# Handing the second half of an expert layer's sums to the attention that follows it

## The chip, the cores and the metric

The kernel runs on one core of one Trainium2 chip. The metric is the device time of one execution, in microseconds (us). Engines are named as the profile names them: PE multiplies matrices (PEld is its weight load), DVE and ACT work elementwise, POOL is the general engine that also issues the indirect DMAs, SP issues the plain DMAs.

## The reference, cut to what matters

The input is 8 batches of 375 frames with 23 features; a first layer makes it 8 batches of 371 tokens with 128 channels, called h. Then four times: `h = h + attention(layernorm(h))` and `h = h + experts(layernorm(h))`. The four attentions differ: L0A is a recurrent delta rule, L1A a windowed softmax attention, L2A a softmax attention in which batch b takes its keys and values from batch b+4 (and b+4 from b), L3A a linear attention. The expert layers, L0F to L3F, route each token to 2 of 16 (L0F) or 8 experts:

```python
_, idx = top_k(scores, 2);  w = weights of the two
out = sum over the two of  w[j] * expert[idx[j]](x)      # L0F and L3F add a shared expert
```

## The kernel before

All of h stays in on-chip memory as 8 x 3 tiles of 128 tokens (the third has 115). One function per layer emits one program for each engine; engines meet by semaphores. Between two layers `next_phase` (L128) is a barrier: PE, ACT and DVE report to POOL, POOL clears every semaphore of the layers one by one (L136, L137) and then lets all go on. `h_done` counts finished batches, and a layer starts when it stands at 8 more than the layer before.

`routed_experts` (L691) treats the batches in two groups of 4, that is 12 tiles each (GT). Tokens are normalised, routed, and their rows scattered by POOL to DRAM in the order of the experts (L1202, two indirect DMAs per tile). Each block of 128 rows has one expert as its owner. SP loads blocks of 4 (L1226) and stores their results to `routed_y` (L1233). For item i the loop on PE (L881) turns a block around (`turn_block`, L816), reads the owner of the next item from memory into a register (`owner_of`, L782, called in L885), multiplies by that expert's first weights (`project`, L825), turns the hidden layer (`turn_hidden`, L846) and multiplies by the second weights (`output`, L854). L0F has 78 blocks and runs its 24 shared-expert tiles before and after them; their expert is known when the program is written. DVE's loop (L1170) also reads an owner in L0F and L1F, just ahead of `hidden` (L1075).

When the blocks of a group are stored, POOL gathers for each of its tiles the two result rows of every token (L1212, two indirect DMAs per tile, into one of GSLOTS = 4 slots), and DVE's `combine` (L1116) adds them to h with their weights (L1121, L1123). The 12 tiles of the first group are combined inside the block loop (L1183 to L1185); those of the second group come after it (L1188), and only when the last of them is done does the layer report its batches and go into the barrier.

The attentions work batch by batch. For each batch DVE computes mean and variance (`ln_stats`), POOL the power of -0.5 (`ln_power`, L216), DVE normalises (`ln_apply`, L223), PE transposes and ACT copies. In `window_attention` POOL also adds the output bias to the batch's h (L1627) ahead of the next `ln_power`. `linear_attention` and `window_attention` are written out over the batches; `crossed_attention` is a hardware loop over 4 pairs (b, b+4), whose DVE program per pair is `maxima`, `finish` for one batch, then the same for the other.

Of the kernel before, what the change touches and what calls it, by code (L numbers as in the profile page):

```python
# [7 lines left out]

# [13 lines left out]
P = 128  # L22
B, L = 8, 371
D = 128
# [10 lines left out]
XSLOTS, YSLOTS, GSLOTS = 4, 3, 4  # L35
# [12 lines left out]

UNROLLED = (L3A, L1A, )
# [24 lines left out]
class Core:  # L74


    def __init__(self, nc, ctx, W, out):
# [34 lines left out]
        self.scattered, self.gathered = [self.sem(f"scattered{j}") for j in range(2)], [self.sem(f"gathered{j}") for j in range(GSLOTS)]  # L112
        self.tables, self.zeroed = self.sem("tables"), self.sem("zeroed")
# [577 lines left out]
def routed_experts(k, pos, layer):  # L691
# [8 lines left out]
    swiglu, relu, silu = kind == "swiglu5", kind == "relu", kind == "silu"  # L700
    NB = (2 * GT_TOKENS + (P - 1) * E) // P
# [26 lines left out]
    yb, got = k.carve([P, YSLOTS, 4, D]), k.carve([P, GSLOTS, 2, D])  # L728
# [4 lines left out]
    wk, ex, wts = k.carve([P, GT, 4]), k.carve([P, GT, 2]), k.carve([P, 2, GT, 2])  # L733
    above, nb, sums, ci, ce = k.carve([P, E, GT]), k.carve([P, E]), k.carve([P, E, E]), k.carve([P, E]), k.carve([P, E])
    rank, place, at = k.carve([P, GT, E]), k.carve([P, GT, 2]), k.carve([P, 2, GT, 2]).bitcast(U32)
# [18 lines left out]
    h_turned, hT_ready, y, y_out, combined = s("h_turned"), s("hT_ready"), s("y"), s("y_out"), s("combined")  # L754
# [17 lines left out]

    def is_block(i):
        return ITEMS[i][0] == "block"

# [193 lines left out]
    def dve(eng):  # L969
# [8 lines left out]
        def statistics(gr):  # L978
            if gr:
                eng.wait_ge(stats, 2)  # L980
            for t in range(GT):
                m = eng.bn_stats(st[:, t, :], k.h[:, gr * GT + t, :])
# [8 lines left out]
        def normalise(gr):  # L991
            eng.wait_ge(rstd, gr + 1)
            for t in range(GT):
                m = eng.tensor_scalar(xn[:, gr, t, :], k.h[:, gr * GT + t, :], mv[:, gr, t, 0:1], rs[:, gr, t:t + 1],
                                      ALU.subtract, ALU.mult)
# [101 lines left out]
        def evict(i, e):  # L1097
# [13 lines left out]
            else:  # L1111
                t = ITEMS[i][1]
                r = ROWS[t % T3]
                eng.tensor_tensor(k.h[0:r, t, :], k.h[0:r, t, :], out[0:r], ALU.add).then_inc(y_out, 1)

        def combine(t):  # L1116
            r, gr = ROWS[t % T3], t // GT
            slot = t % GSLOTS
            eng.wait_ge(k.gathered[slot], 32 * (passes * (2 * GT // GSLOTS) + t // GSLOTS + 1))
            w = wts[0:r, gr, t % GT]  # L1120
            eng.scalar_tensor_tensor(got[0:r, slot, 0, :], got[0:r, slot, 0, :], w[:, 0:1], k.h[0:r, t, :], ALU.mult, ALU.add).then_inc(combined, 1)  # L1121
            eng.wait_ge(combined, 2 * t + 1)
            eng.scalar_tensor_tensor(k.h[0:r, t, :], got[0:r, slot, 1, :], w[:, 1:2], got[0:r, slot, 0, :], ALU.mult, ALU.add).then_inc(combined, 1)  # L1123
            if t % T3 == 2:
                eng.wait_ge(combined, 2 * t + 2)
                eng.sem_inc(k.h_done, 1)

        def limit(ins):
            ins.then_inc(limits, 1)
# [39 lines left out]
        experts_of, waiting = {}, list(range(2 * GT))  # L1169
        for i in range(-LEAD, n + 1):  # L1170
            if 0 <= i + LEAD < n:
                j = i + LEAD
                experts_of[j] = E if not is_block(j) else owner_of(eng, j) if bias else 0
                hidden(j, experts_of[j])
# [6 lines left out]
            if 0 <= i - 1 < n and not (swiglu and is_block(i - 1)):  # L1181
                evict(i - 1, experts_of.pop(i - 1, E))
            gone = i - first - NB - 8  # L1183
            if waiting[0] < GT and gone >= 0 and gone % (3 if swiglu else 2) == 0 and waiting[0] < gone // (3 if swiglu else 2) + 1:
                combine(waiting.pop(0))  # L1185
        if shared:
            eng.wait_ge(y_out, 2 * GT if swiglu else n)
        for t in waiting:  # L1188
            combine(t)

    def pool(eng):
# [12 lines left out]
        for t in range(2 * GT):  # L1204
            gr, r, slot = t // GT, ROWS[t % T3], t % GSLOTS
            if t % GT == 0:
# [1415 lines left out]
```

## Time and profile before

| | us |
|---|---|
| median of 3 runs | 2811.44 (2808.69 to 2817.70) |
| the profiled execution | 2816.16 |
| its span (first to last instruction) | 2814.6 |
| PE busy | 2155.3 (77%), mean granted clock 0.854 |
| DVE, ACT, POOL busy | 1349.4, 919.6, 655.9 |

A row of a timeline gives start, duration, engine, line, operation, tiles and, in brackets, how long the engine had been idle and what released it ("issue": nothing that the profile shows). A row of windows gives a stretch, its length, and for each engine busy time and (xcount), then PEclk, the granted TensorE clock as a share of full speed (0.50 is 1.2 GHz, 1.00 is 2.4 GHz), the DMA engines' busy share and GB/s. A row of waits gives engine, tile, line, what it waited for, and the total in us, the number of times and the longest.

### The profile page before, as it was taken

How to read it: one execution, taken by the hardware profiler on the slowest of the kernel's cores; microseconds unless marked ns; L12 is line 12 of the kernel's file. 1: busy time of each engine (PE TensorE's matmuls, PEld its weight loads, DVE VectorE, ACT ScalarE, POOL GpSimd, SP SyncE). 2: the span in 40 equal slices, each digit the busy share in tenths (PEclk: the TensorE clock that was granted, in tenths of full speed). 3: DMA queues.
4: the chain of work that ended last, by engine and by line, in shares of the span. 5: the costliest groups of instructions: out<-in, count | busy, mean ns of one | idle time of the engine just before them, and what ended most of it. 6: DMA issues, size and time to landing. Idle time of an engine off the chain costs nothing.

```text
span 2814.6 us, 67114 instructions
## 1 busy us (share of the span) xinstructions
PE 2155.3 (77%) x24308; PEld 1629.2 (58%) x24308; DVE 1349.4 (48%) x4126; ACT 919.6 (33%) x2268; POOL 655.9 (23%) x647
## 2 busy tenths in 40 slices
PE   4888888888888885688373991889889489926795
PEld 2777777777777774555253771444444356614785
DVE  4556466556556464666564353332332423425444
ACT  3333433434333432255230330322322034413252
POOL 1112112112112121523324333000000341241634
PEclk6899999999999997666585995999999589968798
DMA  8000000000000001223130222000000021100232
GB/s 253 2 2 3 4 2 4 2 3 3 3 3 3 3 2 52 78 74 83 34 127 29 75 74 79 0 1 0 0 0 0 16 66 51 48 25 1 60 97 70
DMA packets 115710, 101.00 MB, mean 36 GB/s; under 512 B 15113, under 2 KB 106401, under 8 KB 114145
## 3 DMA queue, kind: packets, MB, share of 16 engines
q1 hardware_dynamic: 99010, 72.19, 8.4%
q0 software_dynamic: 16384, 24.47, 3.1%
q8 instruction: 214, 3.51, 0.5%
q14 instruction: 102, 0.84, 0.1%
HBM read 55.29 MB, written 41.20 MB: 34 GB/s over the span
## 4 chain that ended last, share of the span: by engine, by line
PE 48%; issue 22%; DVE 10%; POOL 9%; ACT 3%; DMA 2%; POOLq 1%; DVEq 1%; ACTq 0%; SPq 0%
PE psum L843 8%; PE psum L864 6%; PE psum L1714 5%; PE psum L1694 4%; PE psum L2045 4%; POOL routed_x L1202 3%; PE psum L851 3%; PE psum L1948 3%; PE psum L1723 2%; POOL scratch L1212 2%; PE psum L840 2%; POOL scratch L2428 1%; PE psum L823 1%; POOLq L136 1%; DMA scratch<-routed_y,scratch 1%
## 5 line engine op out<-in xcount | busy, mean ns | idle before, releaser
L1948 PE MATMUL psum<-w_l 64*64 64x64 f32 (+1 forms) x13824 | 495.5, 225 | 74.4 <-DVE w_l L2382 29.1
L1948 PEld LDWEIGHTS psum<-w_l 64*64 64x64 f32 x13824 | 458.6, 137 | 122.8 <-issue 103.6
L1212 POOL DMA_INDIRECT scratch<-routed_y,scratch x192 | 197.9, 1031 | 469.4 <-DMA routed_y<-scratch 308.2
L843 PE MATMUL psum<-w_l,scratch 128*128 x620 | 252.8, 523 | 0.8 <-ACT scratch L908 0.6
L864 PE MATMUL psum<-w_l,scratch 128*128 (+3 forms) x1540 | 246.2, 292 | 0.0
L1202 POOL DMA_INDIRECT routed_x<-scratch x192 | 201.3, 1048 | 150.6 <-DVE scratch L1042 93.3
L864 PEld LDWEIGHTS psum<-w_l,scratch 128*128 128x128 f32 (+1 forms) x1540 | 212.6, 204 | 7.5 <-ACT scratch L936 0.4
L1066 DVE TENSOR_TENSOR scratch<-scratch,psum 128x256 f32<-128x256 f32 (+1 forms) x148 | 78.8, 533 | 240.0 <-ACT scratch L923 240.0
L2215 ACT COPY w_l<-psum 128x512 f32<-128x512 f32 (+1 forms) x240 | 130.0, 542 | 182.2 <-PE psum L1948 181.8
L2045 PE MATMUL psum<-scratch 128*128 128x128 f32 x768 | 123.8, 338 | 58.6 <-issue 24.2
L851 PEld LDWEIGHTS psum<-ident,scratch 128*128 128x128 f32 (+1 forms) x770 | 102.7, 144 | 106.6 <-issue 62.9
L1767 ACT ACTIVATE scratch<-psum 128x742 f32<-128x742 f32 (+1 forms) x96 | 75.7, 788 | 269.2 <-PE psum L1714 269.2
L851 PE MATMUL psum<-ident,scratch 128*128 128x128 f32 (+1 forms) x770 | 148.5, 290 | 10.8 <-DVE scratch L1095 9.7
L2045 PEld LDWEIGHTS psum<-scratch 128*128 128x128 f32 x768 | 120.6, 251 | 60.3 <-issue 60.3
L216 POOL TENSOR_TENSOR ln_rs<-ln_ve,neghalf 128x3 f32<-128x3 f32 x34 | 29.0, 854 | 495.8 <-DVE ln_ve L212 495.8
L1714 PE MATMUL psum<-scratch 128*128 128x371 f32 (+1 forms) x384 | 142.9, 498 | 0.0
L1694 PE MATMUL psum<-scratch 128*128 128x371 f32 x384 | 130.6, 501 | 15.4 <-ACT scratch L1754 14.6
L233 PE MATMUL psum<-ident,xn 128*128 128x128 f32 x102 | 19.2, 302 | 159.0 <-DVE xn L223 153.2
L2421 POOL TENSOR_TENSOR scratch<-scratch,w_l 128x512 f32<-128x512 f32 x25 | 26.3, 1052 | 491.7 <-DVE scratch L2262 491.7
L843 PEld LDWEIGHTS psum<-w_l,scratch 128*128 128x128 f32 x620 | 104.8, 193 | 40.9 <-issue 34.8
L823 PE MATMUL psum<-ident,scratch 128*128 128x128 f32 x264 | 82.2, 311 | 57.1 <-DMA scratch<-routed_x 56.1
L923 ACT ACTIVATE scratch<-psum 128x256 f32<-128x256 f32 (+1 forms) x148 | 70.2, 475 | 166.5 <-PE psum L843 166.5
(318 smaller groups left out, 3896.7 us busy)
## 6 DMA issues: line engine op xcount, KB each, us to landing
scratch<-routed_x SPq DMA_DIRECT2D x60, 256.0 KB, 3.2
routed_y<-scratch SPq DMA_DIRECT2D x60, 256.0 KB, 2.4
routed_x<-zeros SPq DMA_DIRECT2D x1, 4992.0 KB, 21.1
routed_y<-zeros SPq DMA_DIRECT2D x1, 4992.0 KB, 38.1
w_l<-in_l1f_w SPq DMA_DIRECT2D x2, 2048.0 KB, 13.6
w_l<-in_l2f_w SPq DMA_DIRECT2D x1, 4096.0 KB, 17.9
routed_x<-scratch POOLq DMA_INDIRECT x192, 2.3
scratch<-routed_y,scratch POOLq DMA_INDIRECT x192, 2.5
```

The costliest lines, as they stand in the source:

```text
L823: eng.transpose(ps[:, 0, 0:P], xs[:, ld % XSLOTS, c % NB % 4, :], k.ident[:]).then_inc(xs_turned, 1)
L843: m = eng.matmul(ps[:, hid_bank(i, p), 0:F], x, w[:, p * F:(p + 1) * F], start=True, stop=True)
L851: m = eng.transpose(ps[0:R, 5, f * P:(f + 1) * P], h1[:, i % 2, f * R:(f + 1) * R], k.ident[:])
L864: m = eng.matmul(ps[:, 6 + i % 2, 0:D], hT[:, i % 2, f, :], of(w2, e)[:, :, f, :].rearrange("p a d -> p (a d)"), start=f == 0, stop=f == F ...
L1066: eng.tensor_tensor(h1[:, i % 2, :], gated[:, i % 2, :], ps[:, hid_bank(i, 1), 0:F], ALU.mult).then_inc(h1_ready, 1)
L1202: eng.indirect_dma_start(k.xs_dram, bass.IndirectOffsetOnAxis(at[0:r, gr, t, c:c + 1], 0), xn[0:r, gr, t, :], None).then_inc(k.scattered[g ...
L1212: eng.indirect_dma_start(got[0:r, slot, c, :], None, k.y_dram, bass.IndirectOffsetOnAxis(at[0:r, gr, t % GT, c:c + 1], 0)).then_inc(k.gath ...
L1694: m = eng.matmul(ps[:, j, 0:L], q[:, half, g, t * P:(t + 1) * P], kT[:, 1 - half, 4 * g + j, 0:L], start=True, stop=True)
L1714: m = eng.matmul(ps[0:ROWS[t], j, 0:L], kT[:, 1 - half, 4 * g + j, t * P:t * P + ROWS[t]], qm[:, g, 0:L], start=True, stop=True)
L1948: m = eng.matmul(out(p)[h], lhsT(p)[h], rhs(p)[h], start=start, stop=stop)
L2045: i = eng.matmul(wide(bank)[:, p, :], both[:, x, p, :], diagonals[:, x, p, :], start=True, stop=True)
L2215: eng.copy(XX[:, x, j:], squares(x)[:, j:]).then_inc(xt_copied, 1)
```

## The change

1. Where an attention follows at once (after L0F, L1F and L2F, not after L3F), the gathers and combines of the second group are no longer done in the expert layer. The layer ends when its results are stored and the first group is combined; it then counts the four batches as done, though their h is not final. The buffers `got`, `wts`, `at` and the semaphore `combined` no longer belong to one layer, and GSLOTS goes from 4 to 6. `k.tail` hands `gather_rows` and `combine` to the next function.
2. In `linear_attention` and `window_attention` POOL issues the 6 gathers of a late batch in each of the first four batches, and DVE does its 6 sums one batch later. In `linear_attention` the statistics of a batch stand at the end of DVE's loop body, as in `window_attention`.
3. `crossed_attention` is written out instead of a hardware loop. POOL issues 12 gathers after the second and 12 after the third `ln_power`; DVE does 12 sums after each of the first two `finish`. So that the first pairs are final, the expert layer ahead of it takes its tiles in the order 0, 4, 1, 5, 2, 6, 3, 7.
4. PE and DVE read the owner of the next item one step earlier: PE right after `project` and ahead of `turn_hidden`, DVE after `evict` and ahead of the combine.

```diff
-XSLOTS, YSLOTS, GSLOTS = 4, 3, 4
+XSLOTS, YSLOTS, GSLOTS = 4, 3, 6
+    hands_on = pos + 1 < len(k.active)
+    order = PAIRED if hands_on and k.active[pos + 1] == L2A else tuple(range(B))
...
+    def combine(eng, t):
+        r, gr = ROWS[t % T3], t // GT
+        slot = t % GSLOTS
+        eng.wait_ge(k.gathered[slot], 32 * (passes * (2 * GT // GSLOTS) + t // GSLOTS + 1))
+        w, h = wts[0:r, gr, t % GT], k.h[0:r, row_of(t), :]
+        eng.scalar_tensor_tensor(got[0:r, slot, 0, :], got[0:r, slot, 0, :], w[:, 0:1], h, ALU.mult, ALU.add).then_inc(combined, 1)
+        eng.wait_ge(combined, combined_before + 2 * t + 1)
+        eng.scalar_tensor_tensor(h, got[0:r, slot, 1, :], w[:, 1:2], got[0:r, slot, 0, :], ALU.mult, ALU.add).then_inc(combined, 1)
+
+    def gather_rows(eng, t):
+        gr, r, slot = t // GT, ROWS[t % T3], t % GSLOTS
+        if passes or t >= GSLOTS:
+            eng.wait_ge(combined, combined_before + 2 * (t - GSLOTS + 1))
+        for c in range(2):
+            eng.indirect_dma_start(got[0:r, slot, c, :], None, k.y_dram, bass.IndirectOffsetOnAxis(at[0:r, gr, t % GT, c:c + 1], 0)
+                                   ).then_inc(k.gathered[slot], 16)
...
             if 0 <= i + LEAD < n:                                  # routed_experts, PE
-                experts_of[i + LEAD] = owner_of(eng, i + LEAD) if is_block(i + LEAD) else E
                 project(i + LEAD, experts_of[i + LEAD])
+            if 0 <= i + LEAD + 1 < n:
+                experts_of[i + LEAD + 1] = owner_of(eng, i + LEAD + 1) if is_block(i + LEAD + 1) else E
             if 0 <= i < n:
                 turn_hidden(i)
...
         for t in waiting:                                          # routed_experts, DVE
-            combine(t)
+            if t < GT or not hands_on:
+                finish(t)
+        if hands_on:
+            eng.sem_inc(k.h_done, GB)
...
+        for gr in range(2):                                        # routed_experts, POOL
+            for j in range(YSLOTS):
+                eng.wait_ge(stored[j], 16 * len([ld for ld in range(per * (gr + 1)) if ld % YSLOTS == j]))
+            if gr == 0 or not hands_on:
+                for t in range(gr * GT, (gr + 1) * GT):
+                    gather_rows(eng, t)
...
+            if tail and 1 <= b <= GB:                              # linear_ and window_attention, DVE
+                for t in range(T3):
+                    tail.combine(eng, GT + (b - 1) * T3 + t)
+            if b + 2 < B:
+                k.ln_stats(eng, pos, b + 2, b % 2)
...
+            if tail and b < GB:                                    # linear_ and window_attention, POOL
+                for t in range(T3):
+                    tail.gather(eng, GT + b * T3 + t)
             k.ln_power(eng, pos, b + 2, b % 2)
...
+            if tail and b >= GB:                                   # window_attention, POOL, ahead of the bias
+                eng.wait_ge(k.combined, tail.before + 2 * (GT + (b - GB + 1) * T3))
...
-        with eng.Fori(0, B // 2) as i:                             # crossed_attention, every engine
+        for i in range(B // 2):
...
             finish(i, 0)                                           # crossed_attention, DVE
+            if tail and i == 0:
+                combine_batch(0)
+                combine_batch(1)
             maxima(i, 1)
             finish(i, 1)
+            if tail and i == 0:
+                combine_batch(2)
+                combine_batch(3)
...
+            for half in range(2):                                  # crossed_attention, POOL
+                k.ln_power(eng, pos, 2 * i + 1 + half, 1 - half)
+                if tail and i == 0:
+                    for t in range(2 * T3):
+                        tail.gather(eng, GT + 2 * half * T3 + t)
```

## Rows read from the trace of the kernel before

**Rows 1.** Windows: PE, PEld, DVE, ACT, POOL, clock, DMA; end of L1F.
```profile
1699.60:1734.30 34.70, 0.00 (x0) 0.00 (x0) 8.52 (x24) 0.00 (x0) 24.68 (x24) 0.50 0.16 44
```
**Rows 2.** Timeline of DVE and POOL at the ends of L0F, L1F, L2F.
```profile
1370.17 0.29 DVE L1114 TENSOR_TENSOR h<-h,psum 115x128 f32<-115x128 f32 x1 [0.39 <-PE psum L864]
...
1395.23 0.35 DVE L1123 SCALAR_TENSOR_TENSOR h<-scratch 115x128 f32<-115x128 f32 x1
...
1699.69 0.95 POOL L1212 DMA_INDIRECT scratch<-routed_y,scratch  x1 [17.90 <-DMA routed_y<-scratch]
...
1733.92 0.35 DVE L1123 SCALAR_TENSOR_TENSOR h<-scratch 115x128 f32<-115x128 f32 x1
...
2467.23 0.95 POOL L1212 DMA_INDIRECT scratch<-routed_y,scratch  x1 [23.51 <-DMA routed_y<-scratch]
...
2501.52 0.35 DVE L1123 SCALAR_TENSOR_TENSOR h<-scratch 115x128 f32<-115x128 f32 x1
```
**Rows 3.** Waits in L0F's block loop, 1187 to 1349.
```profile
PEld psum L840 <- issue: 45.2, 77, 1.2
...
DVE scratch L1075 <- PE psum L840: 38.5, 66, 1.3
```
**Rows 4.** Windows, DVE line 1075 alone (one per item): 10 shared tiles, then blocks.
```profile
1174.28:1187.00 12.72, 3.57 (x10) 0.75 0.17 49
1187.00:1348.70 161.70, 28.38 (x79) 0.62 0.28 80
```
**Rows 5.** Timeline of DVE: two blocks of L0F that follow closely.
```profile
1246.62 0.36 DVE L1075 TENSOR_TENSOR scratch<-psum,w_l 128x192 f32<-128x192 f32 x1 [0.40 <-PE psum L840]
...
1248.29 0.36 DVE L1075 TENSOR_TENSOR scratch<-psum,w_l 128x192 f32<-128x192 f32 x1 [0.31 <-PE psum L840]
```
**Rows 6.** Windows, POOL line 1212 alone: beside L0F's shared tiles; alone in L1F.
```profile
1357.10:1367.40 10.30, 8.05 (x8) 0.71 0.16 44
1710.20:1718.20 8.00, 6.16 (x6) 0.50 0.17 48
```
**Rows 7.** Timeline of POOL in L1A.
```profile
1423.22 0.87 POOL L216 TENSOR_TENSOR ln_rs<-ln_ve,neghalf 128x3 f32<-128x3 f32 x1 [9.30 <-DVE ln_ve L212]
...
1430.66 1.28 POOL L1627 TENSOR_TENSOR scratch<-h,l1a_out_b 128x128 f32<-128x128 f32 x3
1436.45 0.86 POOL L216 TENSOR_TENSOR ln_rs<-ln_ve,neghalf 128x3 f32<-128x3 f32 x1 [4.51 <-DVE ln_ve L212]
```
**Rows 8.** Timeline of DVE: two combines that wait for nothing.
```profile
1370.50 0.35 DVE L1121 SCALAR_TENSOR_TENSOR scratch<-scratch,h 128x128 f32<-128x128 f32 x1
...
1371.15 0.35 DVE L1121 SCALAR_TENSOR_TENSOR scratch<-scratch,h 128x128 f32<-128x128 f32 x1
```
**Rows 9.** Timeline of POOL in L3A.
```profile
2539.72 0.85 POOL L216 TENSOR_TENSOR ln_rs<-ln_ve,neghalf 128x3 f32<-128x3 f32 x1 [5.74 <-DVE ln_ve L212]
```
**Rows 10.** Timeline of PE and ACT in L2A, after the first two `finish`.
```profile
1825.68 1.51 PE L1694 MATMUL psum<-scratch 128*128 128x371 f32 x4 [0.20 <-DVE scratch L1802]
...
1872.82 0.55 PE L233 MATMUL psum<-ident,xn 128*128 128x128 f32 x3 [1.65 <-DVE xn L223]
...
1874.60 0.48 ACT L240 COPY xT<-psum 128x384 f32<-128x384 f32 x1
```
**Rows 11.** Windows: L0F at either clock, L1A's start and middle; columns as in rows 1.
```profile
1245.00:1250.00 5.00, 3.29 (x16) 1.85 (x14) 3.65 (x15) 2.74 (x12) 0.00 (x0) 1.00 0.22 60
1255.00:1260.00 5.00, 4.71 (x16) 3.10 (x15) 3.44 (x15) 2.57 (x11) 0.00 (x0) 0.50 0.00 0
1410.00:1416.00 6.00, 3.92 (x8) 1.83 (x8) 2.30 (x13) 0.96 (x2) 2.41 (x5) 0.50 1.08 393
1429.00:1436.00 7.00, 6.37 (x43) 4.94 (x41) 5.93 (x22) 2.91 (x9) 2.10 (x4) 1.00 0.11 44
```
**Rows 12.** Windows: L1F's block loop; columns as in rows 1.
```profile
1550.00:1696.00 146.00, 145.79 (x924) 110.66 (x925) 66.90 (x145) 52.91 (x123) 44.40 (x43) 0.98 0.25 69
```

More of the change, by code:

```diff
@@ L9 @@
+from collections import namedtuple
 from contextlib import ExitStack
@@ L47 @@
 }
+PAIRED = tuple(x for i in range(GB) for x in (i, i + GB))
+Tail = namedtuple("Tail", "gather combine before")
 UNROLLED = (L3A, L1A, )
@@ L771, in routed_experts, with row_of @@
     last_of = lambda ld: LOADS[ld][0] * NB + 4 * LOADS[ld][1] + LOADS[ld][2] - 1
+    def row_of(t):
+        return order[t // T3] * T3 + t % T3
     def is_block(i):
@@ L1113, in evict, with finish @@
                 r = ROWS[t % T3]
[L1114 to L1123, printed above, removed]
+                h = k.h[0:r, row_of(t), :]
+                eng.tensor_tensor(h, h, out[0:r], ALU.add).then_inc(y_out, 1)
+        def finish(t):
+            combine(eng, t)
             if t % T3 == 2:
-                eng.wait_ge(combined, 2 * t + 2)
+                eng.wait_ge(combined, combined_before + 2 * t + 2)
                 eng.sem_inc(k.h_done, 1)
-        def limit(ins):
-            ins.then_inc(limits, 1)
         eng.wait_ge(k.h_done, 8 * (pos + 1))
@@ L1168, in dve @@
         eng.wait_ge(assigned, 2)
-        experts_of, waiting = {}, list(range(2 * GT))
+        experts_of, waiting = {0: E if not is_block(0) else owner_of(eng, 0) if bias else 0}, list(range(2 * GT))
         for i in range(-LEAD, n + 1):
             if 0 <= i + LEAD < n:
-                j = i + LEAD
-                experts_of[j] = E if not is_block(j) else owner_of(eng, j) if bias else 0
-                hidden(j, experts_of[j])
+                hidden(i + LEAD, experts_of[i + LEAD])
             if swiglu and 0 <= i + 1 < n:
@@ L1182, in dve @@
                 evict(i - 1, experts_of.pop(i - 1, E))
+            if 0 <= i + LEAD + 1 < n:
+                experts_of[i + LEAD + 1] = E if not is_block(i + LEAD + 1) else owner_of(eng, i + LEAD + 1) if bias else 0
             gone = i - first - NB - 8
             if waiting[0] < GT and gone >= 0 and gone % (3 if swiglu else 2) == 0 and waiting[0] < gone // (3 if swiglu else 2) + 1:
-                combine(waiting.pop(0))
+                finish(waiting.pop(0))
         if shared:
@@ L1423, in pool @@
         eng.tensor_tensor(rs, ve, k.neghalf[:, 0:4], ALU.pow).then_inc(rstd, 1)
[L1424 to L1425 removed]
+        k.ln_power(eng, pos, 1, 1)
+        for b in range(B - 2):
+            if tail and b < GB:
+                for t in range(T3):
+                    tail.gather(eng, GT + b * T3 + t)
+            k.ln_power(eng, pos, b + 2, b % 2)
     return dict(pe=pe, act=act, dve=dve, pool=pool)
@@ L1609, in dve @@
                 copy_values(b)
+            if tail and 1 <= b <= GB:
+                for t in range(T3):
+                    tail.combine(eng, GT + (b - 1) * T3 + t)
             if b + 2 < B:
@@ L1628, in pool @@
             m.then_inc(biased, 1)
+            if tail and b < GB:
+                for t in range(T3):
+                    tail.gather(eng, GT + b * T3 + t)
             if b + 2 < B:
@@ L1773, in act @@
         eng.wait_ge(set_up, 3)
-        with eng.Fori(0, B // 2) as i:
+        for i in range(B // 2):
             copies(i, 0)
@@ L1834, in finish, with combine_batch @@
             m.then_inc(k.h_done, 1)
+        def combine_batch(j):
+            for t in range(T3):
+                tail.combine(eng, GT + j * T3 + t)
         eng.wait_ge(k.h_done, 8 * (pos + 1))
@@ L1846, in dve @@
         eng.wait_ge(set_up, 3)
-        with eng.Fori(0, B // 2) as i:
+        for i in range(B // 2):
             k.ln_stats(eng, pos, 2 * i + 1, 1, i + B // 2)
@@ L1861, in pool @@
         k.ln_power(eng, pos, 0, 0)
-        with eng.Fori(0, B // 2) as i:
-            k.ln_power(eng, pos, 2 * i + 1, 1)
-            k.ln_power(eng, pos, 2 * i + 2, 0)
+        for i in range(B // 2):
+            for half in range(2):
[3 more added lines that the diff above has]
+                        tail.gather(eng, GT + 2 * half * T3 + t)
     return dict(pe=pe, act=act, dve=dve, pool=pool)
```

34 lines of the change are left out of this document (15 added, 19 removed).

## The prediction

> **What bounds the kernel now.** I read the table of busy shares first, then the chain of waits, then windows and timelines of single stages. No engine bounds the whole: PE is busy 77% of the span and the chain changes engine from stage to stage, so each stage has its own limit. Three limits matter here.
>
> First, the ends of L0F, L1F and L2F. In L1F's last 34.7 us PE and ACT do nothing at all; POOL issues 24 gathers and DVE does 24 sums [rows 1]. POOL sets the pace: 6 gathers, one batch, take 8.00 us [rows 6], sums included in their shadow. Only after the last sum does the layer go into its barrier [rows 2].
>
> Second, the block loop of L0F. It needs 161.7/79 = 2.05 us per item against 12.72/10 = 1.27 for shared tiles, whose expert is no register [rows 4]. PE's weight load for `project` (L840) idles 77 times, 45.2 us in all, 0.59 each, released by nothing that the profile shows, and DVE in turn waits 38.5 us for that multiplication [rows 3]. What stands there in the program is the owner's read. The block loops of L1F, L2F and L3F show none of this: PE is busy 145.79 of 146 us in L1F's [rows 12].
>
> Third, the attentions. In L1A a batch is a cycle of 4.51 + 0.86 + 1.28 = 6.65 us over POOL, DVE and PE, of which POOL waits 4.51 for the statistics [rows 7]; in L3A it is 5.74 + 0.85 = 6.59, of which POOL waits 5.74 [rows 9]. POOL has room there, but less than 8.00 us of it.
>
> **The change part by part.**
>
> *Ends taken out.* L0F now ends with its last shared sum, 1370.17 + 0.29 = 1370.46, instead of 1395.23 + 0.35 = 1395.58: 25.1 us. L1F ends when its results are stored, just before POOL's first gather at 1699.69, instead of 1734.27: 34.6. L2F: 2467.23 instead of 2501.87: 34.6. Sum 94.3 [rows 2]. The barrier stays; POOL clears as many semaphores but one, which I cost at nothing. What is late next in L1F and L2F is the last store, which SP and POOL wait for as before. L3F keeps its end: POOL was its limit with 4 slots, so 6 give nothing.
>
> *L1A.* Each of the first four batches puts 8.0 us of gathers on POOL between the bias and the next `ln_power`; queued behind them is that `ln_power`, and for it wait DVE's `ln_apply`, then PE. The first batch hides them: POOL stood idle for 9.30 us there [rows 7]. The next three take 8.0 + 1.28 + 0.86 + about 0.15 of gaps = 10.3 instead of 6.65: 3 x 3.65 = 11.0. DVE's 6 sums, 3 x 0.65 = 2.0 us a batch [rows 8], lie in POOL's shadow in those three (4.51 + 1.28 + 2.0 = 7.8 of DVE's side against 8.0 + 1.28), but not in the fifth, where no gathers follow: 2.0. Sum 13.0. The sum's wait for its gathers ends early, since the gathers of a batch stand ahead of the `ln_power` that DVE needed before.
>
> *L3A.* Nothing hides the first gathers. Four batches take 8.0 + 0.85 + 0.15 = 9.0 instead of 6.6, 9.6, and the last sums show again, 2.0: 11.6. Moving the statistics to the end of the loop body changes no order on DVE.
>
> *L2A.* POOL is idle there, so the gathers hide. DVE's 12 sums are 6 x 0.65 = 3.9 us, twice. After the first `finish` PE has run two items ahead and waits for DVE's next maximum at 1825.68, having stopped for 0.20 us already [rows 10], so 3.9 show in full. After the second they delay the statistics of the next batch, whose transposes end at 1873.37 while ACT takes them up at 1874.60 only [rows 10]: 1.2 us are hidden, 2.7 show. Sum 6.6. Writing out the loop I cost at nothing: at its turn, the second place, ACT still copies for the first batch; if those 1.2 us were the loop's doing instead, its three turns would give back 3.7, and I know of no row for a loss. The other order of tiles in L1F changes addresses only.
>
> *Owners read early.* On PE the read moves from ahead of `project` to behind it. There it runs while the array still multiplies, and `turn_hidden`, queued behind it, needs data that DVE makes late anyway. The trace shows no such placing, so both ends: nothing gained (the 0.59 us return ahead of `turn_hidden`), or all that the loop can lose. DVE keeps its own read; two blocks that follow as closely as any are 1.67 us apart [rows 5], with 0.7 more in the 12 blocks that carry a first-group sum: 67 x 1.67 + 12 x 2.4 = 141 instead of 161.7, 21 us. I take 16, nearer to that end, since the wait named in rows 3 is then gone and nearly all that DVE waited for with it. For the dense loops I take 0. Below nothing the price is the slower rival's.
>
> *PE's clock.* In L0F PE at full clock with 3.29 of 5 us busy is followed by a stretch at half clock [rows 11]. L1A stands at full clock with 6.37 of 7 us busy; stretched to 10.3 us a batch that is about 6.0 of 10.3, L3A alike. I cost it at 4 us in both; the ends are 0 (POOL is the limit whatever PE does) and the rival below.
>
> A rule that speaks against the change: the Trainium skill (SBUF — State Buffer, SBUF: two separate sides) says that POOL "cannot write the descriptors" of its DMAs while DVE holds the port that both share, and tells of about 3.1 us for one beside a copy of DVE's, which as an estimate would make 42 gathers in L1A and L3A some 80 us longer. The trace does not agree where it could: 8 gathers beside L0F's shared tiles, with DVE at work on them, were busy 8.05 us, 1.01 each, and 6 with DVE nearly idle 6.16, 1.03 each [rows 6].
>
> *Sum.* 94.3 + 16 - 13.0 - 11.6 - 6.6 - 4 = 75.1 us less. The profiled execution took 2816.16 (span 2814.6 and 1.6 around it), so 2741; the median of the runs is 4.7 lower, so 2736.
>
> **The rivals.**
>
> *The owner's read only changes place* (its 0.59 us show ahead of `turn_hidden`). For it: PE takes its instructions in order. Against: the array has `project` to do meanwhile. 16 less: 2752.
>
> *PE falls to half clock and the attentions stretch.* In L1A's first batch, where PE starts at half clock [rows 11], POOL waited 9.30 us for the statistics instead of 4.51 [rows 7]; with 1.28, 0.86 and 2.0 of sums a batch would be 13.4 instead of 10.3, so 9 us in three batches, and as an estimate as much in L3A, 18 - 4 = 14 more: 2750, and with the first rival 2766. Against: that batch also waits for the layer's start, and PE so slowed has 4.71 of 5 us to do in L0F [rows 11], no idle engine.
>
> *Slower: the read stalls PE in the dense loops.* L1F, L2F and L3F have 62 blocks each, where PE has no idle time to give [rows 12]. If the read, now between `project` and `turn_hidden`, shows there with the 0.59 us that it shows in L0F, 186 x 0.59 = 110 us come on top and L0F gains nothing: 2752 + 110 = 2862. It turns the change into a loss from 59/186 = 0.32 us a block. Against: in these loops the read is hidden today behind the multiplications ahead of it, and `project` is one of the longest.
>
> *POOL's gathers are locked out* by DVE's work in L1A and L3A. From 75/42 = 1.8 us more per gather the gain is gone; at twice that the kernel takes 2811 + 75 = 2886. Rows 6 speak against it.
>
> *The attentions' gain is larger*, the hiding better than I cost it (no clock loss, all 21 us of L0F, the second 2.7 of L2A hidden): 94.3 + 21 - 28.5 = 87 less, 2724.
>
> **How the numbers follow.** Forecast (65 to 82 less) 0.48; read only moved 0.18; half clock, with or without that, 0.17; larger gain 0.10; dense loops stall 0.04; gathers locked out 0.02; something that leaves less than 8 us, 0.01. Range 2719 to 2768: from the larger gain to both losing rivals together. A measurement of this kernel can tell about 0.3%, 8.4 us, from no change: faster 0.93, same 0.02, slower 0.05.
>
> **What would show it.** L1F's and L2F's last store followed by the barrier at once, and L0F's last shared sum by it; in L0F less than 1.8 us per item and little "issue" ahead of L840's successor; in L1A and L3A, `ln_power` 10 and 9 us apart for three and four batches with POOL never idle between them; in L2A one PE gap of about 4 us behind the first `finish`. Wrong if PE in L1F's block loop shows idle time per block, if a gather on POOL takes well over 1.05 us, or if DVE waits for gathers in an attention.

## The result, and the profile after

| | before | after |
|---|---|---|
| median | 2814.39 (4 runs) | 2740.27 (2733.76 to 2745.56, 4 runs) |
| ratio to before, 95% interval | | 0.9738 (0.9707 to 0.9769) |
| the profiled execution, its span | 2816.16, 2814.6 | 2736.70, 2734.8 |

The change takes 74 us off, 2.6%. A second set of runs of the changed kernel gave 2738.20 (2736.28 to 2744.33), ratio 0.9729 (0.9703 to 0.9756). The forecast was 2736, 75.1 less than before; the two profiled executions are 79.5 apart. The total is near, and its terms are less so. The table compares the two traces by stage, in us; a stage runs from POOL's last instruction of a barrier to that of the next, and the forecast's 4 us for PE's clock are put half to L1A and half to L3A.

| stage | before | after | difference | forecast |
|---|---|---|---|---|
| first layer and L0A | 1115.5 | 1111.4 | -4.1 | 0 |
| L0F | 291.5 | 244.7 | -46.8 | -41.1 |
| L1A | 72.2 | 90.3 | +18.1 | +15.0 |
| L1F | 266.4 | 233.2 | -33.2 | -34.6 |
| L2A | 449.7 | 465.4 | +15.7 | +6.6 |
| L2F | 317.9 | 285.0 | -32.9 | -34.6 |
| L3A | 70.4 | 82.5 | +12.1 | +13.6 |
| L3F | 231.0 | 222.4 | -8.6 | 0 |

The first line can't be put down to the change: in the twelve other traces these layers, whose program is the same in all, take 1109.2 to 1115.0 us. Of the 79.5 between the two profiled executions some 4 are therefore no part of it.

**The ends of L0F and L1F.** Timeline of DVE after the change: the last result, and the first instruction of the next layer; they answer to [rows 2].
```profile
1347.58 0.29 DVE L1145 TENSOR_TENSOR h<-h,psum 115x128 f32<-115x128 f32 x1 [0.25 <-PE psum L893]
1356.16 0.68 DVE L211 BATCH_NORM_STATS2 ln_st<-h 128x6 f32<-128x128 f32 x3 [8.29 <-POOLq L143]
...
1663.22 0.29 DVE L1137 TENSOR_TENSOR scratch<-psum,w_l 128x128 f32<-128x128 f32 x1 [0.33 <-DVE h L808]
1679.65 0.68 DVE L211 BATCH_NORM_STATS2 ln_st<-h 128x6 f32<-128x128 f32 x3 [16.14 <-POOLq L143]
```
Between them no gather and no sum is left, as forecast. But the barrier is not the 11.3 us of before: it takes 8.3 behind L0F and 16.1 behind L1F (and L2F). The chain of waits says why (start, duration, what; L135 is POOL's drain at a layer's end, L142 the clearing of one semaphore):
```profile
1663.54 2.04 DMA routed_y<-scratch
1665.61 5.92 POOLq L135
1671.58 0.04 POOLq L142
```
The last store lands after 2.0 us; then POOL drains its own queue for 5.9, although its last gather ended at 1639.5; then come some 8 us of clears. Before, the drain lasted as long past POOL's last gather, but about half of that lay beside that gather's landing and sum. The same chain of before, from the end of POOL's last gather on ("issue" is the drain, L136 the first clear); the last sum ended at 1734.27 [rows 2], 3.1 us ahead of the first clear:
```profile
1731.39 5.99 issue
1737.38 0.04 POOLq L136
```

**L0F's block loop.** Waits, answering to [rows 3], and DVE's line of one per item, answering to [rows 4]:
```profile
PEld psum L880 <- DVE scratch L1125: 55.4, 80, 1.6
...
DVE scratch L1105 <- issue: 20.3, 61, 0.7
...
DVE scratch L1105 <- PE psum L869: 3.6, 7, 0.9
```
```profile
1183.00:1330.00 147.00, 29.23 (x82) 0.88 0.32 90
```
147.0/82 = 1.79 us per item in place of 2.05. DVE no longer waits for `project` (3.6 us in place of 38.5). PE now waits for DVE's last step (L1125), and 20.3 us ahead of `hidden` are released by nothing: 0.33 per block, where DVE's own read stands. Ahead of the shared tiles, which need no read, DVE shows no such time. So the loop now waits for DVE, and DVE's own read is a part of that. Before, beside DVE's longer waits for PE, it was smaller:
```profile
DVE scratch L1075 <- issue: 6.1, 11, 1.1
```
One thing more changed in this loop: the granted clock rose from 0.62 [rows 4] to 0.88, and PE's busy time fell from 138.2 to 116.0 us. The forecast had no term for a clock that rises.

**L1A and L3A.** Timeline of POOL in L1A, one `ln_power` per batch, answering to [rows 7]:
```profile
1372.49 0.88 POOL L222 TENSOR_TENSOR ln_rs<-ln_ve,neghalf 128x3 f32<-128x3 f32 x1 [1.52 <-DVE ln_ve L218]
1384.63 0.89 POOL L222 TENSOR_TENSOR ln_rs<-ln_ve,neghalf 128x3 f32<-128x3 f32 x1 [2.07 <-DVE ln_ve L218]
1395.23 0.89 POOL L222 TENSOR_TENSOR ln_rs<-ln_ve,neghalf 128x3 f32<-128x3 f32 x1 [0.49 <-DVE ln_ve L218]
1405.47 0.88 POOL L222 TENSOR_TENSOR ln_rs<-ln_ve,neghalf 128x3 f32<-128x3 f32 x1
1415.62 0.86 POOL L222 TENSOR_TENSOR ln_rs<-ln_ve,neghalf 128x3 f32<-128x3 f32 x1 [8.00 <-DVE ln_ve L218]
```
The batches take 12.1, 10.6, 10.2 and 10.2 us, where 10.3 were forecast for three of them and 8.7 for the last, which has sums and no gathers. Why the first is the longest stands in DVE's timeline, and in the answer on the gathers' line:
```profile
1382.55 0.35 DVE L806 SCALAR_TENSOR_TENSOR got<-got,wts,h 115x128 f32<-115x128 f32 x1 [3.44 <-DMA got<-routed_y,at]
```
```profile
L815 POOL DMA_INDIRECT got<-routed_y,at x24: 940/998/1285, 1363.2 to 1404.2; - x24
...
DMA to landing us min/median/max: 2.4/3.3/9.1
```
Issuing a gather costs POOL what it did (median 998 ns, beside a DVE that is busy 63 to 76% of the time in these batches), but one took 9.1 us to land. That figure is of the 8 gathers whose landing this view could tell. By the semaphores' updates in the trace, the gather for which DVE waited until 1382.55 landed at 1382.53, 12.7 us after POOL issued it here:
```profile
1369.79 1.18 POOL L815 DMA_INDIRECT got<-routed_y,at  x1 [0.30 <-issue]
```
That DVE waits for a gather in an attention was one of the prediction's signs of being wrong. PE is no longer at full clock there either (windows, columns as in rows 1; a batch of before is in [rows 11]):
```profile
1384.60:1395.20 10.60, 8.01 (x37) 6.10 (x37) 7.56 (x26) 2.92 (x9) 8.41 (x10) 0.76 0.11 30
```
In L3A four batches take 8.8 to 9.3 us, POOL not idle for over 0.31, and a fifth 9.3, in which it waits 8.4 for DVE:
```profile
2472.32 0.89 POOL L222 TENSOR_TENSOR ln_rs<-ln_ve,neghalf 128x3 f32<-128x3 f32 x1
2481.59 0.85 POOL L222 TENSOR_TENSOR ln_rs<-ln_ve,neghalf 128x3 f32<-128x3 f32 x1 [8.38 <-DVE ln_ve L218]
```

**L2A.** Timeline of PE and DVE after the first and the second `finish`, answering to [rows 10]:
```profile
1763.48 7.80 PE L1736 MATMUL psum<-scratch 128*128 128x371 f32 x16 [3.97 <-DVE scratch L1844]
...
1766.36 0.93 DVE L1844 TENSOR_REDUCE scratch<-psum 128x2 f32<-128x742 f32 x1 [2.10 <-PE psum L1736]
1768.78 0.93 DVE L1844 TENSOR_REDUCE scratch<-psum 128x2 f32<-128x742 f32 x1 [1.49 <-PE psum L1736]
```
```profile
1817.03 0.90 PE L239 MATMUL psum<-ident,xn 128*128 128x128 f32 x3 [5.81 <-DVE xn L229]
1818.50 5.15 PE L1718 MATMUL psum<-xT,l2a_w 128*128 128x384 f32 x8 [0.57 <-ACT xT L246]
```
The forecast gap is there: 3.97 us. What was not forecast is that PE starts again at half clock. Windows of both stretches, columns as in rows 1:
```profile
1763.48:1768.00 4.52, 4.52 (x8) 2.54 (x9) 1.71 (x2) 0.00 (x0) 3.60 (x4) 0.50 0.17 42
1818.50:1823.00 4.50, 4.50 (x7) 2.52 (x8) 0.00 (x0) 1.21 (x3) 0.00 (x0) 0.50 0.00 0
```
DVE's next two maxima come 2.4 us apart in place of 1.25, and the 8 multiplications of `project` take 5.15 us where in the loop of before they took 2.84. The same places before:
```profile
1827.23 0.93 DVE L1802 TENSOR_REDUCE scratch<-psum 128x2 f32<-128x742 f32 x1 [0.77 <-PE psum L1694]
1828.47 0.93 DVE L1802 TENSOR_REDUCE scratch<-psum 128x2 f32<-128x742 f32 x1 [0.32 <-PE psum L1694]
...
1875.21 2.84 PE L1676 MATMUL psum<-xT,l2a_w 128*128 128x384 f32 x8 [1.84 <-ACT xT L240]
```
At the second place PE stood idle for 1.65 + 1.84 us before and for 5.81 + 0.57 after: 2.9 more, where the forecast had 2.7.

**L3F.** Before, POOL stood still there once, for 5.56 us in the second group's gathers, waiting for a slot while DVE had shared tiles to do:
```profile
2786.50 0.94 POOL L1212 DMA_INDIRECT scratch<-routed_y,scratch  x1 [5.56 <-DVE scratch L1121]
```
After, with 6 slots, its 24 gathers run from 2696.85 on with no pause over 0.31.

### The profile page after: what moved, and what is told of

Its sections match the earlier page's. It is cut to its first block, busy times and chain, and to the rows that moved or that the text cites. A ratio compares the mean times of both kernels' runs of the same rounds, so it can differ in the third digit from the quotient of the medians.

```text
span 2734.8 us, 66572 instructions
## 1 busy us (share of the span) xinstructions
PE 2148.8 (79%) x24308; PEld 1618.8 (59%) x24308; DVE 1348.1 (49%) x4126; ACT 920.3 (34%) x2268; POOL 657.8 (24%) x647
## 4 chain that ended last, share of the span: by engine, by line
PE 45%; issue 22%; DVE 13%; POOL 8%; ACT 2%; DMA 2%; POOLq 2%; DVEq 1%; ACTq 0%; SPq 0%
PE psum L872 8%; PE psum L893 5%; PE psum L1756 5%; PE psum L1736 5%; PE psum L2100 4%; POOL routed_x L1227 4%; PE psum L2003 3%; PE psum L880 3%; PE psum L1765 2%; DVE scratch L1113 1%; POOL scratch L2483 1%; POOLq L142 1%; PE psum L1718 1%; PE psum L2168 1%; PE psum L852 1%
## 5 line engine op out<-in xcount | busy, mean ns | idle before, releaser
L815 POOL DMA_INDIRECT got<-routed_y,at x192 | 198.7, 1035 | 372.6 <-DMA routed_y<-scratch 240.4
L893 PE MATMUL psum<-w_l,scratch 128*128 (+3 forms) x1540 | 240.3, 287 | 0.2
L1227 POOL DMA_INDIRECT routed_x<-scratch,at x192 | 201.9, 1052 | 150.9 <-DVE at L1072 93.6
L893 PEld LDWEIGHTS psum<-w_l,scratch 128*128 128x128 f32 (+1 forms) x1540 | 201.7, 195 | 9.9 <-issue 1.2
L1736 PE MATMUL psum<-scratch 128*128 128x371 f32 x384 | 135.5, 515 | 16.3 <-issue 12.1
L953 ACT ACTIVATE scratch<-psum 128x256 f32<-128x256 f32 (+1 forms) x148 | 70.4, 475 | 160.0 <-PE psum L872 160.0
L852 PE MATMUL psum<-ident,scratch 128*128 128x128 f32 x264 | 76.1, 288 | 56.8 <-DMA scratch<-routed_x 55.7
L2437 DVE TENSOR_TENSOR w_l<-w_l,psum 128x256 f32<-128x256 f32 x240 | 95.9, 416 | 45.3 <-PE psum L2003 43.8
```

The costliest lines, as they stand in the source:

```text
L815: eng.indirect_dma_start(got[0:r, slot, c, :], None, k.y_dram, bass.IndirectOffsetOnAxis(at[0:r, gr, t % GT, c:c + 1], 0)).then_inc(k.gath ...
L852: eng.transpose(ps[:, 0, 0:P], xs[:, ld % XSLOTS, c % NB % 4, :], k.ident[:]).then_inc(xs_turned, 1)
L893: m = eng.matmul(ps[:, 6 + i % 2, 0:D], hT[:, i % 2, f, :], of(w2, e)[:, :, f, :].rearrange("p a d -> p (a d)"), start=f == 0, stop=f == F ...
L1227: eng.indirect_dma_start(k.xs_dram, bass.IndirectOffsetOnAxis(at[0:r, gr, t, c:c + 1], 0), xn[0:r, gr, t, :], None).then_inc(k.scattered[g ...
L1736: m = eng.matmul(ps[:, j, 0:L], q[:, half, g, t * P:(t + 1) * P], kT[:, 1 - half, 4 * g + j, 0:L], start=True, stop=True)
L2437: eng.tensor_tensor(Rt[:, m, x], Rt[:, m, x], product(x), ALU.add).then_inc(level, 1)
```

## The experiments

Each is the changed kernel with one edit, unless it says otherwise. Stages are in us, without the barrier behind them, and from one trace each; a whole time that is called single is one execution. In the changed kernel's own two traces they are: L0F 236.4 and 236.3, L1A 82.2 and 82.3, L2A 457.3 and 451.4, L3A 74.4 and 75.9, L3F 222.4 and 222.9.

**1. PE's read late.**
```diff
+                experts_of[i + LEAD] = owner_of(eng, i + LEAD) if is_block(i + LEAD) else E
                 project(i + LEAD, experts_of[i + LEAD])
-            if 0 <= i + LEAD + 1 < n:
-                experts_of[i + LEAD + 1] = owner_of(eng, i + LEAD + 1) if is_block(i + LEAD + 1) else E
```


> The changed kernel with one line of it undone: PE reads the owner ahead of `project` again; DVE keeps its early read. Theory A (the wait was PE's read, and it now lies beside PE's own multiplications): L0F's 78 blocks go from 1.65-1.85 us back to about 2.05, so the time from L0F's first statistics to its last shared sum goes from 236 to about 252-255 us, and the whole becomes 15 to 19 us slower, about 2757. Theory B (DVE's earlier read gave the gain): L0F stays at 236 and the whole within 4 us. Theory C (the shorter L0F comes from the 6 slots, the reads count for nothing): L0F stays within 3 us of 236. The dense loops (L1F 217 us from first statistics to last result) stay within 2 us under all three.

Median 2760.59, ratio to before 0.9801 (0.9773 to 0.983), 20 to 22 above the changed kernel's two medians, which is more than A's 15 to 19. L0F 251.5: +15.1, so somewhat under A's figures. L1F 217.6. The old waits are back, and so is the low clock (window of DVE's line of one per item, 1.97 us each):
```profile
PEld psum L869 <- issue: 47.6, 78, 1.2
...
DVE scratch L1104 <- PE psum L869: 37.6, 63, 1.4
```
```profile
1190.00:1340.00 150.00, 26.86 (x76) 0.65 0.28 78
```
Theory A holds: the place of PE's read makes the 15.1. How much of it is the read's own time and how much the clock that rises when the read has moved, 0.65 to 0.88, this run can't separate. In the other expert layers the early read costs nothing that shows (L1F 217.0 with it, 217.6 without).

**2. DVE's read late.**
```diff
-                hidden(i + LEAD, experts_of[i + LEAD])
+                j = i + LEAD
+                experts_of[j] = E if not is_block(j) else owner_of(eng, j) if bias else 0
+                hidden(j, experts_of[j])
...
-            if 0 <= i + LEAD + 1 < n:
-                experts_of[i + LEAD + 1] = E if not is_block(i + LEAD + 1) else owner_of(eng, i + LEAD + 1) if bias else 0
```


> The changed kernel with DVE's owner read back ahead of `hidden`; PE reads early. In DVE's program only the combine stands between the two places. Theory A (PE's read alone counts): L0F stays within 2 us of 236 us and DVE still shows about 0.31 us of idle time that nothing releases ahead of `hidden`. Theory B (DVE's place counts): L0F becomes 8 to 19 us longer.

Single time 2734.00. L0F 240.1: +3.7, between the two theories. DVE's unreleased time ahead of `hidden` rises only from 20.3 to 23.7 us:
```profile
DVE scratch L1105 <- issue: 23.7, 64, 1.2
```
So PE's place gives about 15 and DVE's about 4, the latter from one trace; together that is what L0F's loop gained (18.5).

**3. L1F keeps its tail.** `hands_on` is false ahead of L2A, which is written out and gets no sums.
```diff
-    hands_on = pos + 1 < len(k.active)
+    hands_on = pos + 1 < len(k.active) and k.active[pos + 1] != L2A
```


> The changed kernel, but L1F does its second group's gathers and sums itself, as before; L2A stays written out and gets none. L1F's end comes back: about 30-34 us from the last result to L2A's start more than with the hand-over. The question is L2A, which took 449.7 us before the change and 465.4 after. Theory A (all of it comes from the sums, and from the clock that falls in the wait for them): L2A comes out at 450 to 451. Theory B (writing the loop out costs about 2 us a turn by itself, by PE's clock at the turn): 455 to 458, with the second `project` of the pairs 1 to 3 at half clock (5.2-5.5 us) as in the changed kernel, where before it took 2.84. Theory C (written out costs all): 462 or more.

L1F's end comes back as expected: with its barrier L1F takes 265.0 in place of 233.2. L2A 445.8; before, as a loop, 441.4. With the barrier, as the ranges count it, that is 453.9: between A and B. In the first two turns the second `project` takes 4.54 and 5.49 us, partly or wholly at half clock:
```profile
1840.60 4.54 PE L1718 MATMUL psum<-xT,l2a_w 128*128 128x384 f32 x8 [1.53 <-ACT xT L246]
...
1948.49 5.49 PE L1718 MATMUL psum<-xT,l2a_w 128*128 128x384 f32 x8 [1.53 <-ACT xT L246]
```
In every written-out turn of the twelve traces that have them, this `project` takes 4.5 to 5.5 us; in all eight turns of a loop (three before, three in run 4, two in run 6) 2.84. That is shown. What it costs L2A is less sure, since one program's traces of L2A lie up to 6 us apart: 441.4 and 439.8 (run 4) as a loop, and 445.8, 443.4 (run 5) and 443.9 (run 11) written out with no wait for sums, so 2 to 6 us.

**4. The kernel before with six slots.** GSLOTS from 4 to 6, nothing else.

> The kernel before with 6 gather slots in place of 4 and nothing else. Theory A (in the changed kernel L3F got shorter because POOL no longer stops for a slot): L3F goes from 231 to about 223-225 us, from the first gather of its second group to the end from 44 to about 38, and POOL's wait of 5.56 us for a sum there is gone; L0F's end gets shorter in the same way, by up to 4 us; L1F's and L2F's ends, where DVE has nothing else to do, stay within 2 us. Theory B (L3F's gain is a matter of the clock or of the early reads): L3F stays at 229 to 232.

L3F 223.9 in place of 231.0, and the 5.56 us wait is gone; L0F with its end 276.4 in place of 280.1, but up to its last shared sum 255.2 and 254.9: the slots give its block loop nothing. L1F with its end 253.9 and 255.1. The ninth gather of L3F's second group, the one that had waited:
```profile
2770.87 0.94 POOL L1212 DMA_INDIRECT scratch<-routed_y,scratch  x1 [0.30 <-issue]
```
Theory A holds: L3F's gain is the slots'. Single time 2800.47.

**5. L2A's sums ahead of `finish`.**
```diff
-            finish(i, 0)
             if tail and i == 0:
                 combine_batch(0)
                 combine_batch(1)
+            finish(i, 0)
             maxima(i, 1)
-            finish(i, 1)
             if tail and i == 0:
                 combine_batch(2)
                 combine_batch(3)
+            finish(i, 1)
```


> The changed kernel; in L2A the first 12 sums stand ahead of the first `finish` of the first pair and the last 12 ahead of the second, where DVE otherwise waits 11 to 14 us for PE, in place of behind them. L2A took 457.3, 453.7 and 451.2 us in three traces with the sums behind, and 445.8 written out without sums. Theory A (the sums cost because PE waits for the maxima queued behind them, and its clock falls in that wait): L2A 445 to 447, the 4.0 us gap of PE after the first `finish` back to about 0.2, no half clock after it. Theory B (the loss is POOL's gathers beside DVE or the wait for them, wherever they stand): 451 to 457 still.

L2A 443.4, single time 2720.72. The first 12 sums now fill part of a wait of DVE for PE, ahead of the first `finish` (first line: the changed kernel, second: this run):
```profile
1743.65 0.54 DVE L1836 COPY scratch<-psum 128x371 f32<-128x371 f32 x1 [10.44 <-PE psum L1765]
1737.59 0.54 DVE L1836 COPY scratch<-psum 128x371 f32<-128x371 f32 x1 [6.54 <-PE psum L1765]
```
PE's 48 score multiplications behind the first `finish` follow without a stop:
```profile
1750.79 15.66 PE L1736 MATMUL psum<-scratch 128*128 128x371 f32 x48
```
Theory A holds, and the gain is larger than it expected: 8.0 and 13.9 against the changed kernel's two traces. POOL's gathers stand where they stood, and L2A is no longer than without them in run 3.

**6. As 5, and pairs 1 to 3 a loop again.** The first pair is written out; `with eng.Fori(1, B // 2) as i` does the others on every engine.

> The sums ahead of `finish`, as in the run with that edit alone, and besides only L2A's first pair written out: pairs 1 to 3 are a hardware loop again. Written out, L2A's turns ran at half clock for about 10 us each; in the loop for 3.4 us each, in seven turns of two traces. Theory A (the written-out turn costs, the loop's does not): three turns with about 3.4 us of half clock each, `project` there 2.84 us, L2A 440 to 443. Theory B (the clock at the turns is chance, or follows from the first pair): 445 to 447, as written out.

L2A 443.6, just outside A's range, and no less than in 5; single time 2721.24. The turns between loop passes do behave as in the kernel before:
```profile
1806.42 4.54 PE L1718 MATMUL psum<-xT,l2a_w 128*128 128x384 f32 x8 [1.59 <-ACT xT L246]
...
1914.78 2.84 PE L1718 MATMUL psum<-xT,l2a_w 128*128 128x384 f32 x8 [1.85 <-ACT xT L246]
...
2020.57 2.84 PE L1718 MATMUL psum<-xT,l2a_w 128*128 128x384 f32 x8 [1.85 <-ACT xT L246]
```
The first line is the turn out of the written-out pair, the others are turns of the loop. What they save was lost in the first pair, where 10.2 us more were at half clock than in 5. That PE loses clock in the written-out turn and not in the loop's is shown; that the loop is worth keeping is not.

**7. Gathers spread over five batches.** 3, 2, 2, 2, 3 tiles in place of 3, 3, 3, 3, each batch's sums one batch later, ahead of the statistics.

> The changed kernel; in L1A and L3A POOL gathers 3, 2, 2, 2 and 3 tiles in the first five batches in place of 3 in each of the first four, and DVE sums a batch one batch later, which also gives its gathers more time to land. L1A took 82.2 to 82.7 us (63.9 before the change), L3A 74.4 to 75.9 (62.5). Theory A (POOL's gathers set the pace: 2 tiles are 5.0 to 5.5 us, so 7.3 to 7.6 a batch in L1A and 6.6, as before, in L3A): L1A 73 to 76, L3A 68 to 70. Theory B (what stretches them is DVE's sums and PE at half clock, not POOL): L1A 79 to 82, L3A 72 to 75.

L1A 79.1, L3A 74.2: theory B's ranges; single time 2733.88. In L1A no sum waits for its gather any more, which is worth as much by itself (run 8). In L3A the sums now stood in the chain from statistics to `ln_power`, and a gather waited 2.33 us for a slot, so this run couldn't tell the theories apart.

**8. L2F's weights one layer later**, during L1F.
```diff
-    before = {... L2F: k.after(L0A, L0F), ...}[layer]
+    before = {... L2F: k.after(L0A, L0F, L1A), ...}[layer]
```


> The changed kernel; the 6 MB of L2F's weights are loaded one layer later, during L1F in place of L1A, so that in L1A only 2.5 MB of L1F's biases are loaded beside the gathers. In L1A gathers took up to 9.1 us to land and one sum waited 3.4 us for its gather. Theory A (the load keeps the gathers from landing, and that sum's wait is what L1A costs above the 15 us that POOL and the sums explain): no gather in L1A lands later than about 4 us, L1A 78.5 to 80. Theory B (the wait is hidden behind POOL's own pace): L1A 82 to 83. L1F within 2 us of 217 under both.

L1A 79.3, L1F 216.7, single time 2733.98. The gathers of L1A land in 3.3 us at most (all 24 of them by the semaphores' updates), and no sum waits for one:
```profile
DMA to landing us min/median/max: 2.5/3.1/3.3
```
Theory A holds. This is the 3.0 us of L1A above the forecast's 15.0.

**9. POOL drains first.** The edit also means to leave out POOL's drain in `next_phase` behind such a layer, but the flag it sets carries another number than the one that is looked up, so that drain stays, with little left to do.
```diff
...
         for gr in range(2):
+            if gr and hands_on:
+                eng.drain()
...
             for j in range(YSLOTS):
```


> The changed kernel; where a layer hands its tail on, POOL drains its own queue before it waits for the last stores, in place of after them. In the changed kernel L1F and L2F take 16.1 us from their last result to the next layer's start: 2.0 until the store has landed, 5.9 for POOL's drain, 8.0 for clearing the semaphores; before the change 11.3 lay behind the last sum, because the drain ran while the last gathers landed. Theory A (the drain is a fixed piece of POOL's own time): 10.1 to 10.6 us at both places, the whole 11 to 12 us shorter; L0F stays at 8.2, where the drain was hidden already. Theory B (what takes the 5.9 us is the first instructions behind a long wait, whichever they are): 15 to 16 still.

10.2 us behind L1F and behind L2F, so 11.8 in the two; the early drain takes 8.9 us in L1F and lies in the wait for the stores. Single time 2718.26, 18 to 22 us below the changed kernel's profiled time and medians, so 6 to 10 of them lie outside the two barriers. Theory A holds. The chain at L1F's end, where L136 is what is left of the drain:
```profile
1660.08 2.04 DMA routed_y<-scratch
1662.14 0.04 POOLq L136
```

**10. Gathers and sums where they are due.** 3, 3, 2, 2, 2 tiles, and the sums behind the statistics but for the three that these need.
```diff
+SPREAD = (0, 3, 6, 8, 10, 12)
+SUMS = {1: ((), (0, 1, 2)), 2: ((), (3, 4, 5)), 3: ((), (6, 7)), 4: ((8,), (9,)), 5: ((10, 11), ())}
...
```


> The changed kernel; in L1A and L3A POOL gathers 3, 3, 2, 2 and 2 tiles in the first five batches, and DVE's sums stand behind the next statistics (where DVE waits about 1 us for POOL's power anyway) except the three that these statistics need. The run with 3, 2, 2, 2, 3 tiles left L3A at 74.2 us because the sums then stood in the chain from statistics to power, 2.0 us in each of four batches, and a gather waited 2.3 us for a slot. Theory A (that is the whole reason; POOL's pace costs 2.4 us in two batches only): L3A 69 to 71 in place of 74.4, L1A 74 to 78 in place of 82.2. Theory B (PE at half clock, or DVE and POOL in each other's way, stretch these stages whatever the order): L3A 73 to 75, L1A 79 to 82.

L3A 73.6, L1A 82.2: theory B; single time 2733.76. One sum of L1A still waits for a gather beside the weights, 2.2 us. POOL now waits again for DVE, 2.8 to 2.9 us a batch in L1A, and the batches still take 10.1 to 10.6. PE's timeline there:
```profile
1396.69 0.70 PE L1503 MATMUL psum<-scratch 128*128 128x256 f32 x2 [3.15 <-DVE scratch L1599]
...
1397.29 1.14 PE L1503 MATMUL psum<-scratch 128*128 128x256 f32 x2
```
Sums behind the statistics hold up DVE's copy of k (L1599), the first thing PE needs for the next batch; PE stands for 3.15 us, and its second pair of multiplications takes 1.14 us at half clock. By these lines three things are nearly as long as one another in a batch of L1A with sums: POOL's gathers, DVE's work, and PE's chain once its clock falls. Taking POOL's share down leaves the other two. No run takes one of these two down, so this last step is argued.

**11. Four edits together**: 5, 8, 9 and 10.

> The four edits that the runs point to, together: L2A's sums ahead of `finish`, POOL's drain ahead of the wait for the stores, L2F's weights one layer later, and L1A's and L3A's gathers and sums where they are due. Each by its own run or estimate: L2A 457 to 443 (8 to 14 us, by the trace compared), the drain 11.8, the weights 3, L1A and L3A 4 to 12. If they add up: 26 to 40 us below the changed kernel, 2700 to 2714. If they hide each other (the weights and the sums both in L1A, the clock in L2A): 2715 to 2725.

Median 2713.55 (2707.36 to 2715.67, 5 runs), ratio to before 0.9633 (0.961 to 0.9655); the changed kernel beside it has 0.9729. L1A 79.0, L2A 443.9, L3A 71.3, 10.2 behind L1F and L2F. It beats both kernels, by 25 us (the changed kernel measured beside it) and by 104, at the small end of what adding up gave. Of the 29 us between its trace and either trace of the changed kernel, the two barriers are 11.8, L2A 7.5 to 13.4, L3A 3.1 to 4.6, and L1A 3.2, little more than the weights' 3.0: without the late gather, the order of run 10 gives L1A 0.3. Why L3A gains more here than in run 10 no run shows.

**12. The changed kernel again.**

> The changed kernel once more, as it is, to see what varies between traces of the same program. Theory A (its time varies by PE's clock in L2A and in the first layer): L2A between 451 and 458 us, all other stages within 1.5 us of the first trace. Theory B (L2A took 457.3 us because of that one trace): 450 to 452. Whole 2734 to 2746.

Median 2738.20 of 4. L2A 451.4, L3A 75.9, the others within 1.1 of the first trace apart from the first layer's 1075.5 and 1071.8. Over the eight traces in which the sums stand behind `finish`, L2A is 451.2 to 457.3, mean 453.7; the first trace is the longest. Neither theory is quite met; the spread goes with the time that PE is at half clock in L2A, 50.8 to 68.5 us in all in those eight, in the same order as L2A's own time; 30.7 and 35.7 in the two traces of the loop of before.

## Why the prediction was right

The total was met because the largest terms, the ends and the owner's read, were right in mechanism and nearly in size, and because the misses of the others cancel, which is luck. By its steps:

*Ends taken out, 94.3.* The gathers and sums went as said. The step put the barrier at nothing, "the barrier stays". It did not stay: 3.1 us less behind L0F, where the drain is now hidden behind the shared tiles, and 4.8 more from the last result on, behind L1F and L2F, than from the last sum on before. Since the store's landing was counted as part of the end, the net miss there is 1.4 and 1.7, and over the three ends it cancels: the step's term was right by that much luck. Run 9 shows the drain to be the reason.

*Owners read early, 16.* Measured 18.5, by runs 1 and 2 some 15 from PE and 4 from DVE; the rival in which the read only moves is out, and so is the slower one: L1F takes 217.0 us without its end, 218.1 before, L2F 268.9 and 269.6. The 4 from DVE was put at nothing: the step says that DVE keeps its own read, though the change moves that read too. Rows 3 showed one wait, and named the read that made it; that DVE's own read would be next could be read only from the 6.1 us of "issue" ahead of L1075, which rows 3 leave out. The clock that rose in this loop from 0.62 to 0.88 is in no term.

*L1A 13.0 + 2.* 18.1; 3.0 of it is the gather that lands late beside the weights (run 8). The step's sentence on the sum's wait looked at the order of instructions on POOL and DVE and left out what else the DMA engines did: the windows of before show them full there [rows 11, first stretch of L1A: share 1.08]. The rest, 15.1, is as summed, though not as made up: the fifth batch cost 3.5 and not 2.0, and a sixth 1.4, where the sum had 2 for PE's clock.

*L3A 11.6 + 2.* 12.1, and 13.6 in the second trace: four batches at 9.0, as the step has it, and a fifth at 9.3.

*L2A 6.6.* The step that failed. 15.7 in the first trace; as a mean over the eight 12.0 against the trace of before and 13.8 against run 4's. The 3.9 of the first gap was right to 0.1, the 2.7 of the second to 0.2. Left out was what the gap does to PE's clock, a term that the prediction had for L1A and L3A and not for L2A, and that writing the loop out could lose: "I know of no row for a loss". Run 3 puts that loss at 4.4, by one trace, and with runs 4, 5 and 11 it lies between 2 and 6; run 5 puts all that the sums cost at 8 to 14.

*L3F 0.* The second miss, of the other sign: 8.6, of which run 4 shows 7.1 in the kernel before; the other 1.5 stay open. "POOL was its limit with 4 slots" had been read from the pace of the gathers, not from the idle time ahead of one of them.

*POOL locked out by DVE.* Not seen: 940 to 1285 ns per gather in L1A, beside DVE at work. By the figure of the Trainium skill (SBUF — State Buffer, SBUF: two separate sides), as the prediction worked it out, L1A and L3A would have been some 80 us longer, as an estimate (88, if it meant 42 x 2.1); they are 30.2 longer in all. The Trainium skill gives this figure in that section for a copy of DVE's, and names copies from SBUF to SBUF as what takes the port; all of DVE's copies in L1A and L3A read PSUM, so that case is not tested here.

So 75.1 was met because what came out worse than forecast, L2A by 9.1, L1A by 3.1 and the ends of L1F and L2F by 3.1 together, stands against what came out better, L3F by 8.6, L0F by 5.7 and L3A by 1.5.

## What to carry to other kernels

Work that is moved off a stage's end goes where the receiving engine waits for something long, not behind the last step of a unit: 12 sums ahead of a wait of 10.4 us cost nothing that shows, the same 12 behind it cost their own time and PE's clock. When the last user of a queue is taken out of a layer's end, look at what lay in its shadow (here POOL's drain), for it is what ends last next. A wait in the trace of before has to be looked up instruction by instruction before a resource is called the limit of a stage: the pace between waits says nothing of one long wait among them.

## What the runs showed of the hardware

- POOL's drain takes 5.92 us at the end of L1F even though the last gather ended 26 us earlier. In eight drains of one trace the range is 0.69 to 5.94; behind L1A, L2A and L3A, which also issue gathers now, it is 3.35, 2.92 and 2.92, where the kernel before, with no gathers there, has 1.37, 0.83 and 0.95. Issued early, ahead of the wait for the stores, it was free (run 9).
- PE fell to half clock in turns of L2A that hardly differ: idle for 1.87 and 1.54 us around the transposes in the second written-out turn, 1.65 and 1.84 in the loop's. Why the one falls and the other does not, no run here settles.
- In L0F's block loop the granted clock rose from 0.62 to 0.88 when PE's read moved behind `project`, and fell to 0.65 when it moved back (run 1).
- Gathers that land in 2.5 to 3.3 us when 2.5 MB of biases are loaded beside them (run 8) took up to 12.7 beside 9 MB (the changed kernel).
